# A two-layer transformer on one core: score groups placed together, two key blocks weighted together, and DMA issues moved

## The chip, the cores and the metric

One Trainium2 chip, one core of it. The metric is device time in microseconds (us) of the whole program. TensorE is called PE here, its weight loads PEld, VectorE is DVE, ScalarE is ACT, GpSimd is POOL, and SyncE, which issues nearly all DMAs, is SP.

## The reference, cut to what matters

The input is x of 4 sequences x 512 tokens x 512 channels, float32. All of this is computed:

```
x = x + attn0(layernorm(x))      # 32 heads of 16 channels, full softmax, biases
x = x + ffn0(layernorm(x))       # one matrix, weights dequantized from codes and block scales, bias
x = x + attn1(layernorm(x))      # 32 heads of 16, rotary embedding, causal mask
x = x + ffn1(layernorm(x))       # three matrices of +1/-1 from bit masks, relu twice, scales
```

In both attentions scores = q k^T / 4, probs = softmax(scores), out = probs v, and then one output matrix. In layer 1 a query sees only keys at or before it, so of the four blocks of 128 keys the block k needs only the queries from 128*k on: 512, 384, 256 and 128 of them.

## The kernel before, in words

**Slots.** The attention is one long pipeline of 256 steps, called slots. A quad is four heads of one sequence; it takes four slots, one for each block of 128 keys, and k is the slot number modulo 4. Slots 0 to 127 are layer 0 and slots 128 to 255 layer 1. Each engine runs through the same slots in a list of its own (the functions called slot, one for each engine); semaphores join the lists. Eighteen slots ahead of slot 0 and some thirty behind slot 255 (LAST is 257) hold dense work alone.

**What a slot does for attention.** PE computes four tiles of transposed, shifted scores (st, line 1251, function shifted_tile), one for each head, in two PSUM banks st0 and st1. ACT takes the exponential of each into probs in SBUF (lines 1125 and 1118, exponentials); in layer 1 a slot with k of 2 or 3 has two heads in one bank and is called joined. In layer 1 POOL then sets the masked half of the diagonal block to zero (L855 and L856, mask). One slot later PE multiplies probs with v and sums over the four key blocks in the bank o (L1268, weigh). After the fourth block ACT copies that bank out (L1108, copy_out), between its first two and its last two exponentials of the slot with k of 0.

**Maxima.** Six slots ahead (LEAD is 6) PE computes plain scores in two groups a slot (L1233, score_pair with i of 0 and 1), and DVE takes their row maxima (L919 in layer 0, L915 in layer 1, pair_max). A group of the next slot can't start before DVE has read the same group of this one. When a quad is complete, DVE splits its maxima (L928, L930), PE transposes them in the slot with k of 2 (L1278, max_transpose), ACT copies them (L1100, copy_max), and SP writes them in two small DMAs of 4 KB beside q (L631, place_max). The next quad's first shifted tile waits for both. In the slot with k of 3 PE waits for that copy ahead of its first score group. The transposes write the bank of the first score group, so they come behind DVE's maxima of that group (the first half of its slot).

**Reciprocals of the sums.** v carries a column of ones, so bank o also holds the sums of the exponentials. SP stores them (L638), reads them back spread over partitions (L650), DVE takes reciprocals (L1067), and SP stores those (L658, store_recs). The list sums_slots gives the slots of the last three, counted from the quad's first. DVE's reciprocal of quad v waits for the landing of the store of quad v-1.

**Dense work.** Behind the attention work of each slot PE does a part of a unit: T (transposes of the normalized tile, L1310), Q, K, V, O, F (three passes of a split product, L80 to L82), H and Y (two passes, L1352, L1353, L1359, L1360). list_units lays them out in advance. Where too little is there, fillers (L1299) keep PE at work. In layer 0 all units use one bank d, so a unit can start only when DVE or ACT has emptied it from the one before. In slots with k of 2 DVE takes the first group's maxima ahead of emptying that bank. H needs its result split: ACT writes the high part, then POOL subtracts to give the low part (L799), except in the last stage, where DVE does.

**SP's list.** SP issues DMAs strictly in its own order and stops at each wait. In a slot: loads of attended values and reciprocals (L602, L610), loads of x (L583), spread sums (L650), q and k rows of a later quad (L624), stores of the q and k parts (L677), stores of x (L588), store_recs (L658), sums and attended values of the last quad (L638, L640, L644), place_max (L631), and weights (L687, L694).

## Time and profile before

| what | value |
|---|---|
| median of three runs | 1269.12 us (1264.49, 1269.12, 1270.38) |
| the profiled execution | 1264.68 us, span 1262.4 us |
| PE busy | 1198.5 us, 95% |
| DVE, ACT, POOL busy | 886.9 (70%), 655.5 (52%), 412.7 (33%) us |
| DMA | 172.01 MB moved, 48.5% of the 16 engines' span |
| mean granted clock of PE | 0.988 |
| slot 0, slot 128, last shifted tile | start at 63.2, 677.1 and 1203.5 us |

The span is the time from the first to the last instruction of the profiled execution. A group of instructions in the profile has its line, engine, operation, what it writes and reads (out<-in) and its count. A busy PE is not PE at its peak, as ends of matmuls are modelled. The granted clock is 1.0 at 2.4 GHz and 0.5 at 1.2 GHz.

### The profile page before, as it was taken

Reading aid. Unit: us, or ns where it says so; the run is one execution under the profiler, and the core shown is the slowest. Engines: PE = TensorE matmul, PEld = TensorE weight load, DVE = VectorE, ACT = ScalarE, POOL = GpSimd, SP = SyncE. Lnnn points to the kernel's source line nnn. Section 1 sums busy time; section 2 is a strip of 40 time slices with the busy share of each in tenths; the row PEclk is TensorE's granted clock in tenths of the full one; section 3 lists DMA queues with packets and bytes.
Section 4 is the critical chain, followed back from the end, with each engine's and each line's share of the span. In section 5 each row is a group of like instructions: output and inputs, shape, how many; then the busy total and the mean of one; then the engine's idle time right before and its main releaser. Section 6 shows DMA issues by size and latency. Waiting matters only on the chain.

```text
span 1262.4 us, 20708 instructions
## 1 busy us (share of the span) xinstructions
PE 1198.5 (95%) x6941; PEld 668.1 (53%) x6941; DVE 886.9 (70%) x1988; ACT 655.5 (52%) x1273; POOL 412.7 (33%) x585
## 2 busy tenths in 40 slices
PE   6999999999999999999999998999979999989988
PEld 4645555555545545455455554555535555555556
DVE  5675856767887768767677875887758577567343
ACT  3165655656664566555655443544435645645523
POOL 1142532103330153212421334454235543433410
PEclk9999999999999999999999998999989999989999
DMA  6756565486433662345632466344565363363220
GB/s 209 235 141 193 160 180 168 123 264 166 117 95 88 192 186 64 85 127 174 174 85 73 119 182 190 87 113 127 170 180 126 79 182 80 79 172 71 78 86 34
DMA packets 136596, 172.01 MB, mean 136 GB/s; under 512 B 31124, under 2 KB 61460, under 8 KB 136492
## 3 DMA queue, kind: packets, MB, share of 16 engines
q1 hardware_dynamic: 136492, 170.70, 48.5%
q8 instruction: 56, 0.92, 0.3%
q14 instruction: 48, 0.39, 0.1%
HBM read 93.01 MB, written 76.55 MB: 134 GB/s over the span
## 4 chain that ended last, share of the span: by engine, by line
PE 76%; DVE 7%; DMA 5%; issue 3%; SPq 3%; ACT 3%; POOL 1%; DVEq 0%; ACTq 0%
PE st L1251 14%; PE o L1268 12%; PE d L80 8%; PE d L81 7%; PE d L82 7%; PE s L1233 7%; PE s L80 3%; DVE row_max L919 2%; PE s L1278 2%; PE s L81 2%; PE s L82 2%; DMA recs_dram<-recs 2%; ACT probs L1125 2%; PE d L1299 2%; PE d L1310 2%
## 5 line engine op out<-in xcount | busy, mean ns | idle before, releaser
L1125 ACT ACTIVATE probs<-st 128x512 f32<-128x512 f32 (+1 forms) x768 | 404.6, 582 | 310.8 <-PE st L1251 309.6
L919 DVE TENSOR_REDUCE row_max<-s 128x2 f32<-128x1024 f32 x256 | 305.2, 1212 | 51.5 <-PE s L1233 50.8
L1251 PE MATMUL st<-q_rows,k_rows 50*128 50x512 f32 (+3 forms) x1024 | 323.8, 415 | 10.5 <-DMA q_rows<-max_rows 4.0
L915 DVE CUSTOM_DVE_ANT_0 s<-s,const 128x128 f32<-128x128 f32 (+3 forms) x512 | 239.8, 514 | 108.4 <-PE s L1233 107.7
L1233 PE MATMUL s<-k_rows,q_rows 48*128 48x512 f32 (+3 forms) x1024 | 295.4, 402 | 16.1 <-DVE row_max L915 13.6
L1251 PEld LDWEIGHTS st<-q_rows,k_rows 50*128 50x128 f32 x1024 | 144.9, 185 | 252.1 <-ACT probs L1125 170.2
L1268 PE MATMUL o<-probs,v_all 128*17 128x512 f32 (+3 forms) x2048 | 229.6, 520 | 0.7 <-POOL probs L856 0.7
L1233 PEld LDWEIGHTS s<-k_rows,q_rows 48*128 48x128 f32 x1024 | 137.6, 186 | 23.8 <-DVE row_max L915 14.3
L855 POOL TENSOR_TENSOR gate<-const 128x1 f32<-128x1 f32 x128 | 25.7, 201 | 236.6 <-ACT probs L1125 166.2
L80 PE MATMUL d<-w_hi,xT_hi 128*128 128x512 f32 x216 | 91.4, 423 | 4.7 <-DVE xT_lo L1035 3.9
L1118 ACT ACTIVATE probs<-st 128x256 f32<-128x256 f32 (+1 forms) x128 | 57.9, 485 | 63.6 <-issue 44.0
L80 PE MATMUL d<-xT_hi,w_hi 128*128 128x512 f32 x200 | 85.0, 425 | 4.4 <-DVE xT_lo L964 2.5
L82 PE MATMUL d<-w_hi,xT_lo 128*128 128x512 f32 x216 | 85.0, 394 | 0.0
L81 PE MATMUL d<-w_lo,xT_hi 128*128 128x512 f32 x216 | 85.0, 393 | 0.0
L804 POOL TENSOR_TENSOR stage_lo<-tmp,stage_hi 128x512 fp32r<-128x512 f32 x32 | 40.4, 1283 | 133.6 <-ACT stage_hi L1158 133.6
L856 POOL TENSOR_SCALAR_AFFINE_SELECT probs<-probs 128x512 f32<-128x512 f32 x128 | 81.7, 639 | 0.0
L81 PE MATMUL d<-xT_lo,w_hi 128*128 128x512 f32 x200 | 79.1, 395 | 0.0
L82 PE MATMUL d<-xT_hi,w_lo 128*128 128x512 f32 x200 | 78.8, 394 | 0.0
L778 POOL TENSOR_SCALAR var_eps<-mean_var 128x1 f32<-128x1 f32 x64 | 17.9, 279 | 183.7 <-DVE mean_var L945 183.5
L915 DVE DVE_READ_ACCUMULATOR2_ANT row_max<- 128x1 f32 x512 | 72.3, 141 | 0.0
L1268 PEld LDWEIGHTS o<-probs,v_all 128*17 128x17 f32 x2048 | 34.0, 95 | 71.8 <-issue 69.6
L819 POOL TENSOR_TENSOR xa<-xa,bias 128x512 f32<-128x512 f32 x32 | 41.9, 1315 | 74.9 <-DMA xa<-in_L_attn_x 55.9
(172 smaller groups left out, 1794.0 us busy)
## 6 DMA issues: line engine op xcount, KB each, us to landing
q_rows<-qk_parts SPq DMA_DIRECT2D x128, 192.0 KB, 3.5
k_rows<-qk_parts SPq DMA_DIRECT2D x128, 192.0 KB, 4.4
qk_parts<-stage_hi SPq DMA_DIRECT2D x32, 512.0 KB, 2.9
qk_parts<-stage_lo SPq DMA_DIRECT2D x64, 256.0 KB, 4.0
att_dram<-o_rows SPq DMA_DIRECT2D x64, 256.0 KB, 2.9
qk_parts<-stage_hi SPq DMA_DIRECT2D x64, 256.0 KB, 4.1
xa<-in_L_attn_x SPq DMA_DIRECT2D x32, 256.0 KB, 4.1
tmp<-att_dram SPq DMA_DIRECT2D x31, 256.0 KB
```

Of the source, the lines that this page charges most:

```text
L80: pe.matmul(out, lhs_hi, rhs_hi, start=first, stop=False)
L81: pe.matmul(out, lhs_hi, rhs_lo, start=False, stop=False)
L82: return pe.matmul(out, lhs_lo, rhs_hi, start=False, stop=last)
L819: pool.tensor_tensor(xa[:, u.n, :], xa[:, u.n, :], bias[:, n, :], ALU.add).then_inc(signal, 1)
L856: pool.affine_select(diagonal, diagonal, [[0, QH], [1, P]], ALU.is_ge, 0.0, base=0, channel_multiplier=-1).then_inc(masked, 1)
L915: masked_max = dve.tensor_tensor_reduce(s_of, s_of, mask[:, T - n:T], 1.0, NEG, ALU.add, ALU.max, row_max[:, v % 2, qt, head:head + 1])
L919: dve.reduce_max(row_max[:, v % 2, qt, heads], scores(layer, i)[:, :, 0:n], AX_X).then_inc(s_max, 1)
L1118: act.activation(probs[:, i % 2, pair:QH:2, q0:T], both[:, :, 0:T - q0], ACT.Exp, scale=SCALE)\
L1125: act.activation(probs[:, i % 2, h, q0:T], st_bank[h % 2][:, q0:T], ACT.Exp, scale=SCALE)\
L1233: mm = pe.matmul(scores(layer, i)[:, place, 0:n], q_rows[at:at + QK_ROWS, v % 3, pair, qt * P:(qt + 1) * P], k_rows[at:at + QK_ROWS, v % 3 ...
L1251: pe.matmul(st_bank[h % 2][:, into], k_rows[at:at + MAX_ROWS, v % 3, h // 2, k * P:(k + 1) * P], q_rows[at:at + MAX_ROWS, v % 3, h // 2, q ...
L1268: mm = pe.matmul(o_bank[32 * h:32 * h + HD + 1, q0:T], v_all[:, gb % 3, k, 8 * g + QH * quad + h, :], probs[:, i % 2, h, q0:T], start=k == ...
```

## The change

- sums_slots: the reciprocals of a quad are stored at its slot 11 where that was 13.
- probs_place: layer 1 keeps probs in two buffers by quad instead of by slot: k of 0, 2 and 3 in one, k of 1 in the other. k of 3 lies at the front of the buffer, so that k of 2 and 3 stand side by side. The exponentials of k of 0 wait for one weighing less (i - 2 where it was i - 1).
- weigh: in layer 1 PE doesn't weigh k of 2 in the slot after it, but one slot later, together with k of 3.
- slot of PE: from slot 122 on (CAUSAL) both score groups stand ahead of the weighing in every slot; before, that was so for k of 2 and 3 alone.
- slot of PE: the transposes of the maxima come first only where the slot is before 122 and holds a unit that is not T. Otherwise they come behind the fillers and behind a whole T, or behind the first quarter of another unit, or last.
- slot of SP: in layer 1 the stores of the output (Y) and the loads of x come behind place_max. The first three loads of x in the last stage are one slot earlier (LAST - 2).
- hurried: the low parts of H in the last but one stage are made by DVE instead of POOL, and DVE does them behind the first group's maxima.

```diff
--- before.py
+++ after.py
@@ -229,9 +229,7 @@
 
     if v == QUADS - 1:
         return 5, 6, 7
-    if v == QUADS - 9 or v > QUADS - 4:
-        return 7, 8, 9
-    return 7, 10, 11 if v + 1 in (QUADS - 9, QUADS - 3) else 13
+    return (7, 8, 9) if v == QUADS - 9 or v > QUADS - 4 else (7, 10, 11)
 
 
 SUMS_AT, RECS_AT, RECS_OUT_AT = ({4 * v + sums_slots(v)[i]: v for v in range(QUADS)} for i in range(3))
@@ -256,6 +254,16 @@
 def of_step(i):
 
     return i // (STEPS // 2), i // BATCH % B, i % BATCH // 8, i // QT % 2, i % QT
+
+
+def probs_place(i):
+
+
+    layer, _, _, _, k = of_step(i)
+    if not layer:
+        return i % 2, 0
+    base = i // QT % 2
+    return (1 - base if k == 1 else base), (0 if k == QT - 1 else k * P)
 
 
 def joined(i):
@@ -280,7 +288,7 @@
         return u.slot - 5
     if u.kind == "O":
         if u.stage == len(STAGES) - 1:
-            return LAST - 1 if u.n < QT - 1 else LAST + 4
+            return LAST - 2 if u.n < QT - 1 else LAST + 4
         return u.slot - (1 if u.layer else 6)
 
 
@@ -338,7 +346,7 @@
 
 def hurried(u):
 
-    return u.stage == len(STAGES) - 1
+    return u.stage >= len(STAGES) - 2
 
 
 def low_by_vector(u):
@@ -715,7 +723,8 @@
                     if s == LAST + 3:
                         load_recs(UNITS[LAST_GROUP])
                     for u in X_AT[s]:
-                        load_x(u)
+                        if u.layer == 0:
+                            load_x(u)
                     if s == FIRST - 2:
                         load_w0(0)
                         load_w0(1)
@@ -753,7 +762,7 @@
                     if s in ROWS_AT:
                         load_rows(ROWS_AT[s])
                     for u in DONE_AT[s - 1]:
-                        if u.kind in "FY":
+                        if u.kind == "F":
                             store_x(u)
                     if s in RECS_OUT_AT:
                         store_recs(RECS_OUT_AT[s])
@@ -761,6 +770,12 @@
                         store_attended(s // QT - 1)
                     if s % QT == 2 and 0 <= s + 2 < STEPS:
                         place_max((s + 2) // QT)
+                    for u in DONE_AT[s - 1]:
+                        if u.kind == "Y":
+                            store_x(u)
+                    for u in X_AT[s]:
+                        if u.layer == 1:
+                            load_x(u)
                     if s + 2 in PIECE_AT:
                         load_piece(PIECE_AT[s + 2])
 
@@ -850,7 +865,8 @@
 
                 def mask(i):
                     q0 = i % QT * P
-                    diagonal = probs[:, i % 2, :, q0:q0 + P]
+                    buf, at = probs_place(i)
+                    diagonal = probs[:, buf, :, at:at + P]
                     pool.wait_ge(exp_done, QH * i + QH)
                     pool.tensor_tensor(gate[:, i % 2:i % 2 + 1], zeros[:, 0, 0:1], zeros[:, 0, 1:2], ALU.add)
                     pool.affine_select(diagonal, diagonal, [[0, QH], [1, P]], ALU.is_ge, 0.0, base=0,
@@ -1056,10 +1072,11 @@
                     for u in DONE_AT[s - 1]:
                         if u.kind != "H":
                             evacuate(u)
-                        elif hurried(u):
-                            low_of_hidden(u)
                     if 0 <= s + LEAD < STEPS and not early:
                         pair_max(s + LEAD, 0)
+                    for u in DONE_AT[s - 1]:
+                        if u.kind == "H" and hurried(u):
+                            low_of_hidden(u)
                     if s in RECS_AT:
                         v = RECS_AT[s]
                         dve.wait_ge(sums_in, 16 * (v + 1))
@@ -1110,19 +1127,22 @@
                 def exponentials(i, pair):
                     layer, _, _, _, k = of_step(i)
                     q0 = k * P if layer else 0
+                    buf, begin = probs_place(i)
+
+                    left = i - 2 if layer and k == 0 else i - 1
                     if joined(i):
                         both = st_bank[pair][:, :].rearrange("p (u t) -> p u t", u=2)
                         act.wait_ge(st_tile, QH * i + pair + 3)
                         if pair == 0:
-                            wait(act, pv_done, i - 1)
-                        act.activation(probs[:, i % 2, pair:QH:2, q0:T], both[:, :, 0:T - q0], ACT.Exp, scale=SCALE)\
+                            wait(act, pv_done, left)
+                        act.activation(probs[:, buf, pair:QH:2, begin:begin + T - q0], both[:, :, 0:T - q0], ACT.Exp, scale=SCALE)\
                            .then_inc(exp_done, 2)
                         return
                     for h in (2 * pair, 2 * pair + 1):
                         act.wait_ge(st_tile, QH * i + h + 1)
                         if h == 0:
-                            wait(act, pv_done, i - 1)
-                        act.activation(probs[:, i % 2, h, q0:T], st_bank[h % 2][:, q0:T], ACT.Exp, scale=SCALE)\
+                            wait(act, pv_done, left)
+                        act.activation(probs[:, buf, h, begin:begin + T - q0], st_bank[h % 2][:, q0:T], ACT.Exp, scale=SCALE)\
                            .then_inc(exp_done, 1)
 
                 def evacuate(u):
@@ -1254,6 +1274,7 @@
                 def weigh(i):
                     layer, b, g, quad, k = of_step(i)
                     q0, v, gb = (k * P if layer else 0), i // QT, layer * B + b
+                    buf, begin = probs_place(i)
                     if k == 0:
                         wait(pe, o_copied, v)
                     if i == 0:
@@ -1266,7 +1287,7 @@
                         pe.wait_ge(exp_done, QH * i + QH)
                     for h in range(QH):
                         mm = pe.matmul(o_bank[32 * h:32 * h + HD + 1, q0:T], v_all[:, gb % 3, k, 8 * g + QH * quad + h, :],
-                                       probs[:, i % 2, h, q0:T], start=k == 0, stop=k == QT - 1, skip_group_check=True)
+                                       probs[:, buf, h, begin:begin + T - q0], start=k == 0, stop=k == QT - 1, skip_group_check=True)
                     mm.then_inc(pv_done, 1)
 
                 def max_transpose(v):
@@ -1377,33 +1398,41 @@
                         score_pair(j, 0)
                     if 0 <= s < STEPS and not beside:
                         shifted_tile(s, 1)
-                    if together and j < STEPS:
+
+                    both = together or CAUSAL <= s
+                    if both and j < STEPS:
                         score_pair(j, 1)
                     if 0 < s <= STEPS:
-                        weigh(s - 1)
+                        layer, _, _, _, k = of_step(s - 1)
+
+                        if layer and k == QT - 1:
+                            weigh(s - 2)
+                        if not (layer and k == QT - 2):
+                            weigh(s - 1)
                     if 0 <= s < STEPS and not together:
                         shifted_tile(s, 2)
-                    if 0 <= j < STEPS and not together:
+                    if 0 <= j < STEPS and not both:
                         score_pair(j, 1)
                     if 0 <= s < STEPS and not together:
                         shifted_tile(s, 3)
 
 
                     turn = s % QT == 2 and 0 <= s + 2 < STEPS
-                    if turn and (s < CAUSAL or not CHUNKS[s]):
+                    if turn and s < CAUSAL and any(UNITS[c[0]].kind != "T" for c in CHUNKS[s]):
                         max_transpose((s + 2) // QT)
                         turn = False
                     if s in FILL_AT:
                         filler(*FILL_AT[s])
                     for idx, begin, end in CHUNKS[s]:
-                        if turn and UNITS[idx].kind != "T":
-                            dense(UNITS[idx], begin, begin + 1)
-                            begin = begin + 1
                         if turn:
+                            first = end if UNITS[idx].kind == "T" else begin + 1
+                            dense(UNITS[idx], begin, first)
                             max_transpose((s + 2) // QT)
-                            turn = False
+                            turn, begin = False, first
                         if begin < end:
                             dense(UNITS[idx], begin, end)
+                    if turn:
+                        max_transpose((s + 2) // QT)
 
                 pe.wait_ge(const_in, 16)
                 for s in range(FIRST, END + 1):
```

## Rows read from the trace of the kernel before

**Rows 1.** page, part 4, the chain that ended last by engine (shares of the span)
```profile
PE 76%; DVE 7%; DMA 5%; issue 3%; SPq 3%; ACT 3%; POOL 1%; DVEq 0%; ACTq 0%
```

**Rows 2.** what DVE waited for at line 1067: releaser, us in total, times
```profile
  DMA recs_dram<-recs: 31.4, 9
```

**Rows 3.** timeline of DVE: start us, us, engine, line, op, out<-in, idle before
```profile
771.62 0.25 DVE L1067 RECIPROCAL recs<-sums 128x16 f32<-128x16 f32 x1 [6.89 <-DMA recs_dram<-recs]
...
935.63 0.25 DVE L1067 RECIPROCAL recs<-sums 128x16 f32<-128x16 f32 x1 [8.09 <-DMA recs_dram<-recs]
```

**Rows 4.** chain of waits in order of time, 745 to 776 us: start, us, what
```profile
764.85 6.68 DMA recs_dram<-recs
```

**Rows 5.** windows, one quad each: length, PE, PEld, DVE, ACT, POOL busy, PEclk, DMA, GB/s
```profile
740.40:755.70 15.30, 15.18 (x101) 8.50 (x100) 12.18 (x41) 7.66 (x16) 3.88 (x9) 1.00 0.69 200
755.70:777.70 22.00, 15.82 (x95) 7.32 (x94) 11.01 (x39) 7.86 (x16) 10.95 (x15) 0.86 0.67 211
...
918.40:942.70 24.30, 16.87 (x98) 8.34 (x97) 11.10 (x39) 7.88 (x16) 8.71 (x15) 0.79 0.70 199
...
1087.10:1103.20 16.10, 15.83 (x102) 9.38 (x102) 9.28 (x36) 9.90 (x20) 7.18 (x12) 1.00 0.39 90
1103.20:1123.10 19.90, 16.38 (x105) 9.79 (x104) 13.70 (x42) 8.29 (x17) 6.88 (x11) 1.00 0.63 194
1123.10:1142.50 19.40, 18.85 (x108) 11.46 (x108) 14.59 (x49) 7.77 (x16) 6.93 (x16) 0.82 0.52 117
```

**Rows 6.** timeline of SP, 1095 to 1130 us
```profile
1115.78 0.51 SPq L588 DMA_DIRECT2D out<-xa  x1
1116.33 1.37 SPq L631 DMA_DIRECT2D q_rows<-max_rows  x2
```

**Rows 7.** timeline of PE, 1122 to 1124 us
```profile
1123.06 0.74 PE L1251 MATMUL st<-q_rows,k_rows 50*128 50x512 f32 x1 [3.38 <-DMA q_rows<-max_rows]
```

**Rows 8.** timeline of PE, slots 155 (k of 3), 156 (0) and 157
```profile
790.61 0.63 PE L1268 MATMUL o<-probs,v_all 128*17 128x256 f32 x8
791.16 0.50 PE L80 MATMUL s<-w_hi,xT_hi 128*128 128x512 f32 x1
...
793.46 0.49 PE L1251 MATMUL st<-q_rows,k_rows 50*128 50x512 f32 x1
...
794.10 0.41 PE L1268 MATMUL o<-probs,v_all 128*17 128x128 f32 x8
...
795.12 0.50 PE L1251 MATMUL st<-q_rows,k_rows 50*128 50x512 f32 x1
795.55 0.39 PE L1299 MATMUL d<-const 128*128 128x512 bf16 x1
...
797.62 1.05 PE L1268 MATMUL o<-probs,v_all 128*17 128x512 f32 x8
```

**Rows 9.** timeline of ACT in slot 156
```profile
793.99 1.08 ACT L1125 ACTIVATE probs<-st 128x512 f32<-128x512 f32 x2 [2.52 <-PE st L1251]
794.96 0.61 ACT L1108 ACTIVATE o_rows<-o 128x512 f32<-128x512 f32 x1
```

**Rows 10.** timeline of POOL in slot 156
```profile
796.76 0.64 POOL L856 TENSOR_SCALAR_AFFINE_SELECT probs<-probs 128x512 f32<-128x512 f32 x1
```

**Rows 11.** timeline of PE and DVE in slots 62 and 63 of layer 0
```profile
364.50 0.68 DVE L964 TENSOR_TENSOR xT_lo<-d,xT_hi 128x512 fp32r<-128x512 f32 x1
...
364.73 0.60 PE L1278 MATMUL s<-const,max_parts 128*8 128x128 f32 x4 [0.78 <-DVE row_max L919]
...
365.24 0.66 PE L1310 MATMUL d<-const,tmp 128*128 128x128 f32 x4
...
366.10 0.50 PE L1233 MATMUL s<-k_rows,q_rows 48*128 48x512 f32 x2
```

**Rows 12.** timeline of SP, a place_max ahead of the quad at 755.7 us
```profile
752.21 1.40 SPq L631 DMA_DIRECT2D q_rows<-max_rows  x2
```

**Rows 13.** timeline of PE in slot 247
```profile
1173.81 0.50 PE L1352 MATMUL s<-w_hi 128*128 128x512 f32 x1 [0.71 <-POOL w_lo L799]
```

## The prediction, made before the changed kernel was run

> **What bounds the kernel now.** I read the page first. PE carries the chain of waits that ended last [rows 1], and it is busy nearly all the time, so what counts is PE's own work and the places where it stood still. Next I asked who made DVE and PE wait. DVE's reciprocals waited for stores of earlier reciprocals, nine times and 31.4 us [rows 2]; the two longest were 6.89 and 8.09 us [rows 3]. In the chain one such store needs 6.68 us to land [rows 4], behind large transfers. Then I cut layer 1 into quads [rows 5]. The quad at 740.4 takes 15.3 us and the one at 1087.1 takes 16.1, at full clock. The quads at 755.7 and 918.4 take 22.0 and 24.3 us with mean granted clocks of 0.86 and 0.79, so PE was at 1.2 GHz in a part of them, behind its standstill. The pair at 1103.2 and 1123.1 takes 19.9 and 19.4; there PE waited 3.38 us for the maxima written beside q [rows 7], whose DMA SP issued at 1116.33 behind a store of x at 1115.78 [rows 6]. Last I read one quad on PE, ACT and POOL instruction by instruction [rows 8 to 10], and the slot with k of 2 in layer 0 [rows 11].
>
> **Store of the reciprocals two slots earlier.** It is issued at slot 11 of its quad instead of 13; the next quad's reciprocal comes at slot 14. Three slots of 3.5 us or more lie between instead of one, against a landing of 6.68 us. The DVE waits should all go, except the ones in the tail, where the slots are the same. Over a plain 15.3 us the quads at 755.7 and 918.4 lose 6.7 and 9.0 us [rows 5]. For the other seven waits, 31.4 - 6.89 - 8.09 = 16.4 us of DVE, DVE's slack hides most; between 0 and 10 us I take 3.5.
>
> **Stores and loads of x behind place_max.** Two transfers of 256 KB and more no longer stand ahead of the maxima at 1116.33. The pair at 1103.2 and 1123.1 costs 19.9 + 19.4 - 2 x 16.1 = 7.1 us over plain quads [rows 5], standstill and slow clock together. The x is needed only by DVE at the end of an O unit, a slot or more later; moved behind one wait it should be in time. If not, DVE stops ahead of maxima and PE a slot later, at the landing of one x load, some 3 to 6 us once.
>
> What is late next in these three places is the maxima's own DMA. It has to land between SP's issue, just behind ACT's copy, and the next quad. At 752.21 it was issued 3.5 us before the quad at 755.7 [rows 12], and PE had no wait. Behind the stores of q and k parts a small store took 6.68 us [rows 4]; the maxima there now come due about 2.9 us after their issue, so I let PE wait 1.7, 2.0 and 0.9 us in the three places, 4.6 together (bounds 0 and 3 x 3.4, the wait of rows 7). Sum: 6.7 + 9.0 + 7.1 - 4.6 = 18.2 us, and 3.5 for the rest.
>
> The Trainium skill (DMA: Bandwidth & Descriptors, Queues, rings and completion order) says that each DMA engine consumes the descriptors of a ring in ring order. By that rule only transfers moved from ahead of the maxima help, and the part stores still ahead of them keep their price; by a fixed landing as in rows 12, nothing would be left of the 4.6 us and the sum below would be 4.6 us better. Rows 4 and 7 speak for the rule.
>
> **Two key blocks weighted together, both score groups first (31 quads of layer 1).** In the slot with k of 3 the weighing stands from 790.61 to the next matmul at 791.16 [rows 8], 0.55 us that go. They come back in the slot with k of 0. There PE now spends 795.55 - 793.46 = 2.09 us before its dense work. But in this stretch it isn't full: ACT's first two exponentials end at 793.99 + 1.08 = 795.07 [rows 9] and the last shifted tile starts at 795.12 [rows 8], so PE is waiting for ACT. The new order puts the second score pair (0.33 us, two 512-column matmuls in two row groups) and the 256-column weighing (two blocks of 0.24) ahead of the third tile. Tile, scores and second tile take 794.10 - 793.46 = 0.64; scores 0.33; weighing 0.48 + 0.36; the last two tiles side by side 0.33: 2.14 us, against 2.09. So the block of k of 2 is weighted in time that ACT cost anyway. With k of 1, where the same matmuls stand in another order, I take a gain of 0.07. A quad is shorter by 0.55 - 0.05 + 0.07 = 0.57 us; 31 make 17.7. Where ACT was later (quads with H units) PE had 0.15 us more of waiting, some 1 us over all: 18.5 us.
>
> Against it: ACT's copy of bank o must now wait for the longer weighing, so it starts about 2.0 us into the slot instead of 794.96 - 793.46 = 1.50 [rows 9]; the last two exponentials and POOL's mask move with it. The mask ended at 796.76 + 0.64 = 797.40 and the weighing began at 797.62 [rows 8, 10]: 0.22 us of slack, plus 0.17 by which the second score pair moves that weighing. In short slots (3.55 us) 0.1 to 0.2 us are missing, in slots of 4.3 us none. Nine short ones: 1.5 us (bounds 0 and 31 x 0.5). The first score pair with k of 0 and 1 also needs DVE's maxima of the slot before about 1 us sooner; DVE is done in time in all but a few slots. Value 17.0 us, range 5 to 20.
>
> The slot with k of 3 is 0.55 us shorter, so every place_max has about 2.9 us instead of 3.5 [rows 12]. Bounds: no wait, and 31 x 0.55 = 17 us; I take 2.0, since windows under 3 us exist already where little dense work stands.
>
> **The transposes of the maxima later.** This speaks against the change. In slot 62 the transposes wait for DVE until 364.73, then the T unit starts at 365.24, because only at 364.50 + 0.68 = 365.18 has DVE emptied bank d [rows 11]. So the transposes stand in time in which T couldn't run. Turned round, T still starts at 365.24, the transposes follow at 365.24 + 0.54 = 365.78, 1.05 us later, ACT's copy too, and the first score group of the next slot, at 366.10 just behind that copy, too. In-order PE loses all of it. Ten slots of layer 0 have T with k of 2: in five (2, 18, 34, 62, 94) the bank comes free as late as here, 1.05 each; in five (54, 58, 86, 90, 118), where ACT's copy had to wait for exponentials anyway, I take 0.70. Together 8.7 us. From slot 122 on five slots (122, 126, 166, 198, 242) hold fillers and a T; there the shift is T's 0.54 us: 2.7. Slots 150 and 190 have six fillers ahead now, 1.4 us, of which 0.75 exceeds the slack of the copy: 1.5. Slots 78 and 110, with two fillers, gain and lose nothing, as the copy sets the next score group either way. Sum 12.9 us of loss; bounds 0 (if the order only fills waits) and 16.
>
> **Low parts of H on DVE, loads of x a slot earlier.** PE waited 0.71 us for POOL's low part in slot 247 [rows 13] and about as long in slot 250. DVE does it in about 0.7 us instead of 1.28, but stands behind ACT's high part with its second maxima queued behind; slack there is a few tenths. Gain 1.2, bounds -2 and 2.5. In the tail x was there before it was needed: 0.
>
> **Sum.** 18.2 + 3.5 + 17.0 - 2.0 + 1.2 - 12.9 = 25.0 us. From the profiled 1264.7 us that makes 1239.7. The median before is 4.4 us above that execution; such late landings vary from run to run and most are gone, so I add a little and say 1241 us, against 1269.12.
>
> **Rivals.**
> First, the maxima's DMA becomes the bound (slower than before). Place: the first shifted tile of each quad. The window shrinks to 2.9 us everywhere; if landings took 2.9 + x, PE would lose 31x us. From x of 0.8 on the gain of 25 is gone, and at rows 7's landing of over 6 us some quads drop to the slow clock as well: about 1285 us. For it: rows 4 and 7. Against: at a DMA share of 0.69 to 0.67 [rows 5] the maxima of rows 12 were in time at 3.5 us. Chance 5%.
> Second, the merging gains little, since ACT, the mask or DVE takes the place of PE's waits: 5 us instead of 17, 1253 us. For it: the mask's slack of 0.22 us. Against: ACT is busy half of the time. Chance 15%.
> Third, the stalls are replaced, not removed: PE gets 8 of 18 us, as the maxima land late behind the part stores and the clock drops all the same: 1251 us. Chance 15%.
> Fourth, the later transposes cost nothing, because DVE and not PE paces these slots: 1241 - 11 = 1230 us. For it: DVE's maxima are late in just these slots. Against: the heavy slots behind them are PE's. Chance 17%.
> That the edits don't do what they say: 3%, near 1266 us.
> The forecast itself has 45%, with 1234 to 1249.
>
> **Chances.** A change under 0.5% (6 us) can't be told from none here. Faster by more: 0.92; within it: 0.03; slower: 0.05. The range of 8 in 10 is 1228 to 1257 us.
>
> **What would show it.** Right: no wait of line 1067 outside the tail; quads at full clock in places of the two long ones, about 15 us each; slots with k of 3 shorter by 0.55 us and slots with k of 0 unchanged; weighing of k of 0 waiting for the mask by tenths. Layer 0 (614 us from slot 0 to slot 128) longer by about 6 us, 9 to 10 lost at T slots and 3 won. Wrong: a layer 0 that is shorter, PE waiting for the maxima's DMA in most quads, or slots with k of 0 longer by 0.5 us.

## The result and the profile after

The changed kernel takes 1257.26 us, median of 6 runs (1252.79 to 1259.4), against 1266.7 us of the kernel before in the same comparison (1264.49 to 1270.38). The ratio is 0.9919, 95% interval 0.9894 to 0.9943: 0.8% faster, about 10 us. The forecast was 1241 us with a range of 1228 to 1257, so the direction was right, the gain was less than half of the 25 us forecast, and the time lies at the edge of the range, just outside it.

The profiled execution took 1257.8 us (before 1264.7), with a span of 1255.9 us (before 1262.4). By the first shifted tile of slots 0, 128 and 255, layer 0 went from 614.0 to 630.2 us, layer 1 from 526.2 to 504.7, and the tail from 59.1 to 58.6. The forecast had layer 0 longer by 6 us. It is longer by 16.2.

Windows of the profile after, one quad each: length, PE, PEld, DVE, ACT and POOL busy, granted clock of PE, DMA share, GB/s.

```profile
62.30:79.50 17.20, 16.38 (x78) 6.68 (x78) 13.15 (x18) 10.52 (x20) 9.77 (x9) 0.70 0.38 91
...
515.30:534.30 19.00, 17.38 (x93) 7.75 (x92) 13.91 (x19) 10.62 (x20) 7.98 (x8) 0.86 0.24 63
534.30:556.30 22.00, 21.61 (x111) 10.86 (x110) 15.09 (x20) 10.83 (x20) 0.00 (x0) 0.88 0.28 65
753.60:768.30 14.70, 14.54 (x100) 8.36 (x100) 11.15 (x39) 7.78 (x16) 3.31 (x9) 1.00 0.72 215
768.30:787.70 19.40, 13.63 (x92) 6.47 (x92) 10.13 (x41) 7.88 (x16) 11.75 (x15) 1.00 0.78 241
787.70:804.10 16.40, 16.37 (x98) 9.61 (x99) 11.10 (x42) 7.89 (x16) 7.75 (x13) 0.90 0.39 107
926.80:944.00 17.20, 14.24 (x95) 7.04 (x95) 10.13 (x41) 7.88 (x16) 10.00 (x15) 1.00 0.84 255
```

The quad at 753.6 answers to the first of [rows 5]: 14.70 us where it was 15.30, so 0.60 less, where the forecast had 0.57. The quad at 768.3 answers to the 22.0 us one. It takes 19.4, and the one behind it 16.4 where its counterpart took 15.8 (slots 152 to 155, from 777.7 to 793.5 us). The two are 2.0 us shorter, of which the merging's 0.57 a quad makes 1.1: of 5.0 us forecast net for this place, 0.9 came. The quad at 926.8 (24.3 us in [rows 5]) takes 17.2, which is a gain of 7.1; with the quad behind it, and without the merging's share, this place won 6.2 us of 7.0 forecast. The quads of slots 232 and 236 take 33.3 us where they took 39.3. In layer 0 the quads at 62.3 and 515.3 show mean granted clocks of 0.70 and 0.86. In the profile before the same quads had the full 2.4 GHz and took 13.4 and 15.8 us; here PE ran at 1.2 GHz in a part of them.

What DVE's reciprocals waited for in the profile after (releaser: us, times), which answers to [rows 2]; then PE's shifted tiles, before and after, by the page of the profile (busy us, mean ns, idle before them in all, and the part of it that ended with the maxima's DMA):

```profile
L1084 DVE RECIPROCAL recs<-sums x64: 234/243/254, 114.3 to 1205.3; 128x16 f32<-128x16 f32 x64
its engine sat idle before it (us, times) until:
  DMA recs_dram<-recs: 9.6, 3
```

```profile
L1251 PE MATMUL st<-q_rows,k_rows 50*128 50x512 f32 (+3 forms) x1024 | 323.8, 415 | 10.5 <-DMA q_rows<-max_rows 4.0
```

```profile
L1271 PE MATMUL st<-q_rows,k_rows 50*128 50x512 f32 (+3 forms) x1024 | 307.1, 424 | 11.3 <-DMA q_rows<-max_rows 8.3
```

The same for PE's score groups, matmuls and weight loads together, before and after:

```profile
  DVE row_max L915: 27.9, 6
  DMA k_rows<-qk_parts: 5.0, 8
```

```profile
  ACT max_rows L1117: 7.5, 20
  DVE row_max L935: 6.9, 11
  DVE row_max L931: 5.9, 10
  DMA k_rows<-qk_parts: 3.7, 4
```

The 31.4 us of DVE waiting for stores of reciprocals are 9.6; the three waits left (at 1092.7, 1191.2 and 1205.3 us) belong to quads whose slots in sums_slots weren't changed. Two waits of PE grew: the one for the maxima's DMA from 4.0 to 8.3 us, and the one for ACT's copy of the maxima from none to 7.5 us in 20 places, which is the later place of the transposes. The waits for DVE's maxima fell from 27.9 to 12.8 us, and those for rows of k from 5.0 to 3.7. (Each DMA of the maxima moves 8 KB; the 4 KB said above are wrong.) Three places of the timeline of PE after, the first in slot 94 of layer 0, the others in slots 150 and 152:

```profile
527.33 0.66 PE L1331 MATMUL d<-const,tmp 128*128 128x128 f32 x4 [1.28 <-DVE xT_lo L980]
527.82 0.60 PE L1299 MATMUL s<-const,max_parts 128*8 128x128 f32 x4
529.19 0.79 PE L1253 MATMUL s<-k_rows,q_rows 48*128 48x512 f32 x2 [0.34 <-ACT max_rows L1117]
...
777.92 0.71 PE L1253 MATMUL s<-k_rows,q_rows 48*128 48x128 f32 x4 [1.41 <-DMA k_rows<-qk_parts]
...
787.73 0.50 PE L1271 MATMUL st<-q_rows,k_rows 50*128 50x512 f32 x1 [3.50 <-DMA q_rows<-max_rows]
```

In slot 94 the order is T, transposes, next score group, each behind a wait, as the forecast drew it from [rows 11]. Directly behind it, from 529.2 us, the clock is granted low for 10.2 us. In slot 152 PE stands for 3.50 us until the maxima land (forecast 1.7), and a wait of 1.41 us for rows of k in slot 150, which had no term, comes ahead of it.

### The profile page after: what moved, and what is told of

It is laid out like the page before. It is cut to its first block and busy times, and to the rows that moved or that the text cites. A ratio compares the mean times of both kernels' runs of the same rounds, so it can differ in the third digit from the quotient of the medians.

```text
span 1255.9 us, 20681 instructions
## 1 busy us (share of the span) xinstructions
PE 1190.8 (95%) x6914; PEld 668.5 (53%) x6941; DVE 878.7 (70%) x1996; ACT 659.4 (53%) x1273; POOL 407.1 (32%) x577
## 5 line engine op out<-in xcount | busy, mean ns | idle before, releaser
L1271 PE MATMUL st<-q_rows,k_rows 50*128 50x512 f32 (+3 forms) x1024 | 307.1, 424 | 11.3 <-DMA q_rows<-max_rows 8.3
L1253 PE MATMUL s<-k_rows,q_rows 48*128 48x512 f32 (+3 forms) x1024 | 281.6, 400 | 11.2 <-ACT max_rows L1117 7.5
L1271 PEld LDWEIGHTS st<-q_rows,k_rows 50*128 50x128 f32 x1024 | 137.4, 187 | 249.7 <-ACT probs L1145 155.0
L1253 PEld LDWEIGHTS s<-k_rows,q_rows 48*128 48x128 f32 x1024 | 131.7, 188 | 20.8 <-issue 7.2
L871 POOL TENSOR_TENSOR gate<-const 128x1 f32<-128x1 f32 x128 | 28.4, 222 | 251.5 <-ACT probs L1145 174.4
L1289 PEld LDWEIGHTS o<-probs,v_all 128*17 128x17 f32 x2048 | 37.6, 96 | 80.9 <-issue 69.9
L793 POOL TENSOR_SCALAR var_eps<-mean_var 128x1 f32<-128x1 f32 x64 | 17.2, 269 | 176.3 <-DVE mean_var L961 176.1
```

The lines of the kernel that those rows point to most:

```text
L1253: mm = pe.matmul(scores(layer, i)[:, place, 0:n], q_rows[at:at + QK_ROWS, v % 3, pair, qt * P:(qt + 1) * P], k_rows[at:at + QK_ROWS, v % 3 ...
L1271: pe.matmul(st_bank[h % 2][:, into], k_rows[at:at + MAX_ROWS, v % 3, h // 2, k * P:(k + 1) * P], q_rows[at:at + MAX_ROWS, v % 3, h // 2, q ...
L1289: mm = pe.matmul(o_bank[32 * h:32 * h + HD + 1, q0:T], v_all[:, gb % 3, k, 8 * g + QH * quad + h, :], probs[:, buf, h, begin:begin + T - q ...
```

## Experiments

Each is compared with the kernel before in 5 rounds. "The base" is e1. In e9, e13 and e14 part of a load is left out, so these three compute another output; they are there to measure, not to be used. The two theories that the first four runs weigh are the forecast's mechanism with late maxima (A) and what each expectation names against it.

**e1: the transposes back in their old place.** All else of the change stays.

```diff
-                    if turn and s < CAUSAL and any(UNITS[c[0]].kind != "T" for c in CHUNKS[s]):
+                    if turn and (s < CAUSAL or not CHUNKS[s]):
                         max_transpose((s + 2) // QT)
```

> The changed kernel with the transposes of the maxima where the kernel before has them; all other edits stay. Theory A (the later transposes cost layer 0 about 9 us of PE time in ten T slots and some more by the slow clock that follows, and layer 1 about 4): about 1242 us, layer 0 back to 612 to 614 us from slot 0 to slot 128 with no stretch at 1.2 GHz in it, layer 1 about 500. Rival B (layer 0 grew for another reason, such as other landing times of DMAs): layer 0 stays near 625 to 630 and the time near 1255.

Measured: 1245.08 us, ratio 0.9815 (0.979 to 0.984). Layer 0 takes 613.3 us, with no slow clock from slot 0 to 128 in its profile. The new place of the transposes costs 12.2 us of the change, and this version beats both kernels.

**e2: the new place of the transposes alone**, on the kernel before.

> The kernel before with the later transposes alone. Theory A: 1266.7 + 9 (layer 0) + 3 to 4 (layer 1) and 0 to 8 by the slow clock: 1279 to 1287 us; slots 18, 34, 62, 94 and the ones behind them 1.0 us longer together, 54, 58, 86, 90, 118 with theirs 0.7. Rival B (the edit is neutral alone, and the loss needs the other edits): 1264 to 1269.

Measured: 1279.14 us, ratio 1.0102 (1.0075 to 1.013), again 12.2 us. Quads with a T unit in the slot with k of 2 are longer by 1.0 or 0.7 us at full clock. Two stretches of low clock came in layer 0, at 369.8 us (10.2 us long, behind slot 62) and at 530.2 us (3.4 us long, behind slot 94); the changed kernel has one behind slot 94, too, and none behind slot 62.

**e3: only the store of the reciprocals earlier** (slot 11 instead of 13), on the kernel before.

> The kernel before with the reciprocals stored at slot 11 alone. Theory A (the DVE waits go, and the maxima's own DMA is late next in the same places): 6 to 10 us of the 15.7 us of the two long quads come back, with 1 to 3 elsewhere: 1255 to 1259 us; quads at slots 148 and 188 16 to 20 us long instead of 22.0 and 24.3. Rival B (all of the standstill was the reciprocals'): 1266.7 - 15.7 - 3 = 1248. Rival C (nothing, since the landing of the maxima takes the whole of the wait): 1266.

Measured: 1258.09 us, ratio 0.9927 (0.9908 to 0.9946), 8.9 us. The reciprocals' waits went where their slots had been moved, and PE stood for the maxima's DMA instead: 3.72 us at slot 152, 3.07 at 192, 3.31 at 236, each with 6.8 us of low clock at it. In the profile the quads at slots 148 and 152 are 0.9 us shorter together, those at 188 and 192 by 5.2; that is nearly all that the execution won (6.8 us).

**e4: only the merged weighing and both score groups first**, on the kernel before.

> The kernel before with the two key blocks weighted together and both score groups first, alone. Theory A (0.57 us a quad in layer 1, less 2 to 3 for maxima that land late): 1266.7 - 17.7 + 3 = 1252 us; slots with k of 3 shorter by 0.58, the others unchanged. Rival B (ACT's copy and the mask take half of it back): 1258 to 1260, with slots k of 0 or 1 longer by 0.2 to 0.3.

Measured: 1261.34 us, ratio 0.9951 (0.9934 to 0.9968), 5.6 us. Plain quads are shorter by 0.57 us, all of it in the slot with k of 3, which is theory A's pattern; the total, between the two, is nearer to theory B's. The waits that set the quads around slots 151 and 191 stayed, and take up what is won ahead of them. Timeline of PE in this run:

```profile
762.48 0.71 PE L1246 MATMUL s<-k_rows,q_rows 48*128 48x128 f32 x4 [1.37 <-DMA k_rows<-qk_parts]
...
772.30 0.69 PE L1246 MATMUL s<-k_rows,q_rows 48*128 48x384 f32 x2 [5.86 <-DVE row_max L925]
```

**e5: the score groups apart again**, on the base: `both = together` instead of `both = together or CAUSAL <= s`.

> The changed kernel with the transposes of the maxima in their old place (1245.1 us, the base of this set) and with the two score groups of the causal slots apart again, except where they were together before; the merged weighing stays. Theory A, the order itself is worth time: the slot with k of 3 stays 0.55 us short, but in the slot with k of 0 the second score group stands between the third and the fourth shifted tile again, so these two no longer run side by side; +0.3 us in 31 such slots, less 1 to 4 us from the standstills in slots 148, 150, 168, 185, 196, 219 and 229, which go: about 1251 us. Theory B, what the second score group costs by waiting for DVE's maxima a slot early outweighs its order: 1240 us.

Measured: 1243.2 us, ratio 0.9813 (0.9787 to 0.9838), not to be told from the base. Neither theory's number came. The 0.3 us in slots with k of 0 didn't come back (they differ by 0.00 in plain quads), so the fourth shifted tile waited for ACT anyway; slots 148, 168 and 188 got 0.57, 0.91 and 0.58 us shorter, and slot 192, which waits for the maxima, 1.5 longer, with 3.4 us of low clock at it. In this profile PE stood 3.63 us for rows of k at slot 150, and not for the maxima at slot 152. The order of the score groups earns nothing here; the 0.57 us of a quad is the merging's.

**e6: every block weighted in its own slot**, on the base: `weigh(s - 1)` alone instead of the two conditions.

> The same base (1245.1 us) with every key block weighted in the slot behind its own, as in the kernel before; the score groups stay together. Theory A: the 0.55 us in each slot with k of 3 comes back on PE, 31 times, 17 us, and the place of the maxima's DMA grows by as much, so the waits for it at slots 152, 192 and 236 shrink by 0.5 us each: about 1259 us. Theory B, the merging only moved waits to ACT's and DVE's side and to the mask: 1248 us.

Measured: 1252.61 us, ratio 0.988 (0.986 to 0.990), 7.5 us lost against the base, about as near to theory B (1248) as to A (1259). In 23 of the 32 quads of layer 1 the slot with k of 3 is longer by 0.53 to 0.60 us, 13 us together. In nine it isn't, and slots 148, 168, 185, 188 and 196 got shorter by 0.4 to 0.8: there DVE or a DMA sets the time, and PE, 0.57 us earlier, only waits longer.

**e7: the maxima of three quads in a DMA queue of their own**, on the base. ACT issues them behind its copy:

```diff
+                    if v in (38, 48, 59):
+                        act.wait_ge(max_copied, v + 1)
+                        for odd in range(2):
+                            at = HALF * odd + QK_ROWS
+                            act.dma_start(q_rows[at:at + PARTS, v % 3, :, :].bitcast(F32),
+                                          max_rows[odd * 4:odd * 4 + 4, :].bitcast(F32)).then_inc(max_in, 16)
```

> The same base (1245.1 us); in the three quads that begin at slots 152, 192 and 236 ACT issues the two DMAs of the maxima behind its own copy instead of SP, so they stand in another queue than the stores of the q and k parts. Theory A, the maxima land late because they stand behind the part stores in SP's queue: PE's standstills at these three slots (4.2, 2.6 and 1.2 us) fall under 0.5 us each and the slow clock behind them goes: 1236 to 1239 us. Theory B, the transfers share the 16 DMA engines and the memory whatever their queue: the standstills stay within 0.5 us, 1245 us.

Measured: 1245.71 us, ratio 0.9831 (0.9808 to 0.9855), nothing won. The page's list of queues (packets, MB, share) shows that the transfers did take another one, q10. The timeline of ACT's queue shows them issued right behind the copy, and PE's that it stood for them all the same, 4.67 us (4.16 in the base):

```profile
q1 hardware_dynamic: 136456, 170.65, 49.1%
...
q10 hardware_dynamic: 36, 0.05, 0.0%
```

```profile
764.51 1.89 ACTq L1123 DMA_DIRECT2D q_rows<-max_rows  x2
...
772.24 0.49 PE L1278 MATMUL st<-q_rows,k_rows 50*128 50x512 f32 x1 [4.67 <-DMA q_rows<-max_rows]
```

The waits at slots 192 and 236 were 1.87 and 2.37 us (2.61 and 1.19 in the base). How much such waits differ between executions, e10 and e12 show below. The DMA view of this run tells when the first of these transfers moved: nothing in q10 from the issue at 764.5 to 768.45 us (first line, the only data queue in that stretch), and all six packets from there to 769 us (second line):

```profile
q1 hardware_dynamic: 840, 1.04, 76.7%
```

```profile
q10 hardware_dynamic: 6, 0.01, 4.0%
```

So a transfer with nothing ahead of it in its own queue still began about 4 us late, and SP's queue order alone doesn't make the maxima late. What it waited for isn't shown, and as all three transfers from ACT fell into such stretches, no run shows how soon one starts elsewhere. The Trainium skill (DMA: Bandwidth & Descriptors, Issuing engines are not separate DMA queues) says that DMAs started by different engines run on the same 16 DMA engines and interleave there. This trace agrees as far as it goes: from 768.45 to 769 us the six packets of q10 stand among 70 of q1.

**e8: the new place only in slots without a unit**, on the base.

> The same base (1245.1 us) with the new place of the transposes only where the slot holds no unit (fillers alone, s of -2 among them); in slots with a T unit they stay ahead of it. Theory A, the slow clock of layer 0 belongs to the long standstill of the T slots: layer 0 takes 613.3 + 5 x 0.70 = 616.8 us, no slow clock between slots 4 and 128, 1249 us in all. Theory B, any later transposes bring the slow clock: layer 0 above 620 us, over 1252 us in all.

Measured: 1244.37 us, ratio 0.9816 (0.9794 to 0.9839), no change. The expectation counted wrongly: the five quads at 0.70 us hold a T, too, and they stayed at 0.00 here. So slots without a unit cost nothing, and the 12.2 us belong to those with a T. The low clock at slot 114 (behind a wait of 1.51 us for rows of k) shows that not every such stretch of layer 0 needs a late transpose.

**e9: the loads for the O units cut**, on the base.

```diff
+                    cut = 16 if CAUSAL < u.slot < STEPS else T
-                    sp.dma_start(attended_tiles(u)[0], vals).then_inc(at_in[m % 2], 16)
+                    sp.dma_start(attended_tiles(u)[0][:, 0:cut], vals[:, :, 0:cut]).then_inc(at_in[m % 2], 16)
```

> The changed kernel with the transposes in their old place (1245.1 us), and of the two loads of 256 KB for each O unit between slots 128 and 254 (the attended values and their reciprocals) only the first 16 of 512 columns are moved; the rest of these tiles is left as it was, so the output is another. All instructions and waits stay. Such pairs are issued at slots 147 and 148, 187 and 188, 230 and 231, one to three slots ahead of the three maxima that land late. Theory A, the maxima are late behind these loads, whatever their queue: the standstills at slots 152, 192 and 236 (4.2, 2.6 and 1.2 us) fall under 0.8 us each, the slow clock behind them goes: 1234 us, 1230 to 1238. Theory B, the stores of the q and k parts hold them up: slots 152 and 192 still stand for 2.5 us or more together, over 1241 us.

Measured: 1232.35 us, ratio 0.9728 (0.9706 to 0.975), 12.7 us better. Layer 1 takes 492.6 us (base 506.6). Slots 150, 192 and 236 have no wait over 0.8 us, slot 152 one of 2.01 instead of 4.16, and the low clock behind them is gone. The windows of the three quads of slots 148, 152 and 188, in the base and here:

```profile
751.80:771.30 19.50, 13.42 (x92) 6.38 (x92) 10.46 (x41) 7.99 (x16) 11.72 (x15) 0.99 0.84 248
771.30:789.00 17.70, 17.66 (x98) 10.48 (x98) 11.16 (x42) 7.88 (x16) 7.72 (x13) 0.82 0.33 89
911.70:928.70 17.00, 13.91 (x97) 6.94 (x97) 10.18 (x41) 7.88 (x17) 9.61 (x15) 1.00 0.84 259
```

```profile
751.80:767.50 15.70, 13.20 (x94) 6.38 (x94) 10.52 (x41) 7.87 (x16) 12.35 (x15) 1.00 0.77 207
767.50:782.30 14.80, 14.80 (x98) 8.92 (x98) 11.05 (x42) 7.77 (x16) 7.71 (x13) 1.00 0.39 77
906.50:920.80 14.30, 13.81 (x97) 6.94 (x97) 10.05 (x41) 7.87 (x16) 8.56 (x13) 1.00 0.78 215
```

All three quads are near a plain one now. The first two lines of each also price the slow clock: the quad of slot 152, whose PE work is the same, takes 17.70 us with 6.8 us of it at 1.2 GHz and 14.80 without. The DMA view tells how long a small load took that stands behind such a pair at slot 147; first in the run of e5, then here:

```profile
sums<-sums_dram SPq DMA_DIRECT2D x1, 8.0 KB, 8.4
```

```profile
sums<-sums_dram SPq DMA_DIRECT2D x1, 8.0 KB, 2.5
```

**e10: the maxima ahead of the part stores of their slot**, on the base (`place_max` moved ahead of `store_parts` where k is 2). As the trace shows, the edit doesn't do this at the places that matter.

> The same base (1245.1 us); in the slots with k of 2 of layer 1 SP issues the maxima ahead of that slot's stores of q and k parts; all else keeps its order. Up to three part stores of 256 KB stand behind the maxima then at slots 150 and 190, none at slot 234. Theory B, the stores hold the maxima up: each moved one is worth 0.7 us, the standstills at 152 and 192 go from 4.2 and 2.6 to 2 and 0.5 us, 1239 us. Theory A, the attended loads do: the standstills stay within 1 us, 1243 to 1246 us; if the parts then come too late for the rows of the next quads, up to 1250.

Measured: 1244.5 us, ratio 0.9819 (0.9795 to 0.9843), no change; PE stood 3.92 us at slot 152 and 3.56 at 192. But SP's timeline shows that all the stores of parts ahead of slot 152 are still issued ahead of the maxima, in the same order as in the base. Its last rows ahead of the maxima:

```profile
762.37 0.64 SPq L685 DMA_DIRECT2D qk_parts<-stage_hi  x1
763.05 0.61 SPq L685 DMA_DIRECT2D qk_parts<-stage_lo  x1
763.70 0.62 SPq L685 DMA_DIRECT2D qk_parts<-stage_hi  x1
764.42 0.62 SPq L591 DMA_DIRECT2D xa<-in_L_attn_x  x1
766.15 1.44 SPq L639 DMA_DIRECT2D q_rows<-max_rows  x2
```

These stores stand in the slots before, so there was nothing to move at slots 150, 190 and 234. In the whole run three part stores changed place with one pair of maxima, at slot 134 (705.37 us), where nothing was late. So this run says nothing about what the part stores cost. What it does show, as at the three places it is the base once more: the waits for the maxima differ by about 1 us between executions of the same order (3.92, 3.56 and none over 0.3 against 4.16, 2.61 and 1.19).

**e11: earlier reciprocals and x behind the maxima**, on the kernel before.

> The kernel before with two parts of the change: the reciprocals stored at slot 11 of their quad (alone: 1258.1 us), and stores and loads of x of layer 1 behind the maxima. Theory A, my term: the pair of quads around slot 236 gets 6.2 us back, 1252 us. Theory B, with the x out of the way the maxima there still land behind the attended loads: 1 to 3 us, 1255 to 1257 us.

Measured: 1257.18 us, ratio 0.9934 (0.9912 to 0.9955). That is 9.0 us against 8.9 with the reciprocals alone. The x's own 6.2 us never came in the comparison; in the profile the wait at slot 236 fell from 3.31 to 1.08 us, but in the versions with x behind the maxima it lies anywhere from none over 0.3 us (the changed kernel) to 2.75 (e12).

**e12: e5 and e10 together.**

> A version meant to be the fastest: the changed kernel with the transposes in their old place, the score groups of the causal slots apart as before (1243.2 us together), and the maxima issued ahead of the part stores of their slot. If the part stores count, 1238 us; if only the attended loads do, 1243 us; slower than 1245 if the rows of quads 38 and 48 come late behind the part stores that now wait for ACT's copy.

Measured: 1243.88 us, ratio 0.9829 (0.9806 to 0.9853). As e10's edit moves nothing at the three places, this is nearly e5 again (1243.2 us). PE stood 1.87, 2.38 and 2.75 us for the maxima at slots 152, 192 and 236, where e5's profile has none over 0.3, 1.89 and 1.78. So a single wait can differ by almost 2 us between executions of nearly the same order, and the times of whole runs are surer than it.

**e13 and e14: only one load of the pair cut**, the reciprocals in e13, the values in e14.

> The changed kernel with the transposes in their old place (1245.1 us), and of the load of the reciprocals for each O unit between slots 128 and 254, which sends each of 8 rows to 16 partitions, only 16 of 512 columns are moved; the attended values are loaded whole; the output is another. With both loads cut it took 1232.4 us. Theory A, the broadcast reads the same few rows over and over and holds the transfers up: 1232 to 1235 us, and a small load issued behind the pair at slot 147 lands after less than 4 us instead of 8. Theory B, two loads of 256 KB count alike: half of the 12.7 us, 1239 us. Theory C, the values do it: 1243 to 1246 us.

> The counterpart: the attended values cut to 16 of 512 columns, the reciprocals loaded whole; the output is another. Theory A (the broadcast): 1243 to 1246 us. Theory B (alike): 1239 us. Theory C (the values): 1232 to 1235 us.

Measured: 1231.07 us, ratio 0.9706 (0.9686 to 0.9727), and 1234.99 us, ratio 0.9725 (0.970 to 0.9749). Either one gives the whole gain of both. None of the three theories said so. In e13 PE stood 1.29 and 0.37 us for the maxima at slots 152 and 192; in e14 it still stood 2.23 and 1.41, with 6.8 us of low clock at the first, though the total is about that of e9. It fits a stretch in which the DMA engines have slightly more to move than time to do it, but that is an argument and not shown: both loads read 8 rows, and e16 bears on another reading.

**e15: the second pair a slot earlier**, and all pairs behind the rows loads of their slot, on e5, all data moved.

> Nothing left out. The changed kernel with the transposes in their old place and the score groups of the causal slots apart as before (1243.2 us), and from slot 128 on the pair of loads for the second O unit of a batch issued a slot earlier (slots 147, 187, 230 instead of 148, 188, 231), all of these loads behind the rows loads of their slot. The maxima then have the pairs 3 slots behind them instead of 2 and the rows are ahead: if it is the pair's own time that counts, the standstills at 150, 152, 192 and 236 shrink by about half, 1238 us; if the pair only moves the jam to the next transfers, 1243 us or more.

Measured: 1247.31 us, ratio 0.9833 (0.981 to 0.9856): no gain. There is no wait for the maxima over 0.3 us at slots 152 and 192 (e5: none over 0.3 and 1.89), and others took their place, as this timeline of PE shows (slots 151 and 191, then 236):

```profile
768.50 0.69 PE L1259 MATMUL s<-k_rows,q_rows 48*128 48x384 f32 x2 [1.19 <-DVE row_max L937]
...
924.10 0.44 PE L1259 MATMUL s<-k_rows,q_rows 48*128 48x384 f32 x2 [2.09 <-DVE row_max L937]
...
1104.61 0.49 PE L1277 MATMUL st<-q_rows,k_rows 50*128 50x512 f32 x1 [2.47 <-DMA q_rows<-max_rows]
```

**e16 and e17: the same bytes from 16 rows instead of 8**, on the base (e16) and on e5 (e17).

```diff
-                    sp.dma_start(attended_tiles(u)[1], of.unsqueeze(1).to_broadcast([8, HD, T])).then_inc(at_in[m % 2], 16)
+                    twice = rep_dram[m].rearrange("h c t -> (h c) t")
+                    sp.dma_start(attended_tiles(u)[1], twice.unsqueeze(1).to_broadcast([16, 8, T])).then_inc(at_in[m % 2], 16)
```

> Nothing left out. The changed kernel with the transposes in their old place (1245.1 us); for the O units up to slot 217 a small transfer (32 KB) writes each of the 8 rows of reciprocals twice into memory, three slots ahead, and the load then reads 16 rows, each sent to 8 partitions, instead of 8 rows, each sent to 16. The bytes into the tile are the same, the outermost size of the source is 16 instead of 8. Theory A, a transfer runs on as many of the 16 DMA engines as its outermost size allows: the load of the reciprocals takes half of its time, the small load behind the pair of slot 147 lands about 1.0 us sooner, and the standstills at slots 150, 152 and 192 lose about half: 1238 to 1240 us. Theory B, the engines are spread alike and the memory reads of the same rows are slow: nothing won, and the added transfers cost SP 0.6 us each: 1245 to 1247 us.

> Nothing left out. The same on the version with the score groups of the causal slots apart as before (1243.2 us). Theory A: 1236 to 1238 us. Theory B: 1243 to 1245 us.

Measured: 1244.11 us, ratio 0.9816 (0.9793 to 0.9839), and 1242.25 us, ratio 0.9789 (0.9766 to 0.9811). Theory A's gain didn't come: e16 equals its base, and PE stood 3.60 us at slot 152. The edit changes only the load of the reciprocals; the load of the attended values still reads 8 rows. e17 has the lowest ratio of the complete versions, 2.1% under the kernel before, but its interval overlaps that of e5. The windows of DMA work behind the pair of slot 147, first in e5, then in e16:

```profile
753.00:757.50 4.50, 4.29 (x39) 1.88 (x38) 3.19 (x14) 3.46 (x7) 4.50 (x6) 1.00 0.52 129
758.00:764.00 6.00, 2.37 (x16) 1.01 (x15) 1.71 (x6) 2.58 (x5) 2.81 (x5) 0.97 1.03 255
```

```profile
753.00:757.50 4.50, 4.17 (x35) 1.79 (x33) 2.76 (x12) 3.04 (x6) 3.99 (x6) 1.00 0.89 181
758.00:764.00 6.00, 4.14 (x32) 1.62 (x26) 2.38 (x13) 2.59 (x5) 3.40 (x6) 1.00 1.07 253
```

In e16 the engines are busier early (0.89 for 0.52), but the next six microseconds are full in both: 1.03 and 1.07, at 255 and 253 GB/s. In the base, with the old form of the load, a first window that lies alike reads 0.69, so what the form does to the spread isn't settled by these. That this form wins no time is shown.

The full stretch ends before the maxima land. In the base they were issued at 764.12 us, and PE stood for them from 767.2 to 771.3:

```profile
757.50:763.50 6.00, 4.37 (x32) 1.99 (x30) 2.61 (x14) 2.58 (x5) 3.09 (x6) 1.00 1.07 301
763.50:770.50 7.00, 3.68 (x20) 2.07 (x18) 3.88 (x12) 1.87 (x4) 3.45 (x4) 1.00 0.75 260
765.50:769.00 3.50, 1.68 (x7) 1.05 (x6) 2.75 (x9) 1.00 (x3) 2.20 (x4) 1.00 0.57 206
```

From 765.5 to 769.0 us little more than half of the engines' time is used, and still the maxima aren't there. A share near one half is also what e5 shows while the pair of loads with their 8 rows is moved (0.52). So an uneven backlog, with some of the 16 engines done and the others behind, fits as well as too much data does. e16 spread only one of the two loads and so doesn't refute it.

## Why the forecast missed

By its terms, in us of gain (the kernel before is near 1267 in all comparisons):

| term | forecast | measured |
|---|---|---|
| reciprocals earlier, x behind the maxima | 21.7 | 9.0 alone (e11) |
| merging and both score groups, with the shorter window of place_max | 15.0 | 5.6 alone (e4); merging 7.5, score groups about 0 in company (e6, e5) |
| low parts of H | 1.2 | not run alone; 1.9 in slots 247 and 250 of e6's profile, which has no merging |
| transposes later | -12.9 | -12.2 (e1, e2) |
| sum | 25.0 | 9.4 |

The rows don't add up to 9.4: what was measured alone makes about 4, and the parts win more in company. Without the transposes the forecast had 37.9 us of gain, and e1 measured 21.9. The missing 16 us are in the first two terms.

**The step that failed: what stands in the place of the removed waits.** The forecast took the waits for the reciprocals' stores as gone with all that they cost (6.7 and 9.0 us over plain quads, 3.5 elsewhere). Against that it set only PE's wait for the maxima at three places, 4.6 us, from a landing of about 6.7 us [rows 4] against a window of 2.9 us. It had nothing for the slow clock behind these waits and nothing for the rows of k. e3 shows the reciprocals by themselves: 15.5 us forecast (19.2 less 1.7 and 2.0), 8.9 measured. There PE stood for the maxima 3.72 and 3.07 us at slots 152 and 192, where 1.7 and 2.0 were forecast, with 6.8 us of low clock at each. At all three places it was 8.0 us in the base (4.16, 2.61 and 1.19) and 5.6 in the whole change (3.50 and 2.08), so there the wait alone was not far off the 4.6. The rest had no term. At slots 148 and 152 of the changed kernel 0.9 of 5.0 us came: of the 4.1 missing, 1.8 are the longer wait for the maxima, 1.4 the wait for the rows, and the other 0.9 fall beside the 3.4 us of low clock at 788.6. Removing a wait for one DMA there uncovers the next. This was the third rival, "the stalls are replaced", held at 15%.

**The cause of the lateness** is shown in part. The forecast leaned on the part stores ahead of the maxima in the ring, and cited the Trainium skill (DMA: Bandwidth & Descriptors, Queues, rings and completion order) for ring order. With the maxima alone in another queue nothing was won, and their packets began about 4 us after the issue (e7). What the part stores cost was not measured, since e10 moved none of them there; but with the loads for the O units cut and all part stores in place, the whole took 12.7 us less, and PE stood 2.01 us at slot 152 instead of 4.16 and not over 0.3 us at the other two (e9). Taking 256 KB out of each pair of these loads, or nearly all of both, gave 10 to 14 us (e9, e13, e14). No order of the whole data that was tried came under 1242 us. e13 is 37.9 us under the kernel before, as much as the forecast had counted without the transposes, but that is a coincidence: the cut itself spares more than the maxima's waits. With all data in place, neither the pair a slot earlier (e15) nor one load spread over 16 rows (e16) gave it. So the loads for the O units hold the maxima up. Whether they do it by their amount or by filling only a part of the engines, and how to carry all of them without the jam, stays open.

**x behind the maxima.** The 7.1 us read as the price of a store of x at 1115.78 [rows 6, 7] were mostly not its price. That pair of quads also holds loads for O units (slots 230, 231 and 233), and of 6.2 us net forecast for this term, 0.1 came in the comparison of e11 with e3. The wait there, 3.38 us before and 3.31 in e3, was still 1.08 in e11 with the x out of the way. Single profiles don't settle it: the quads of slots 232 and 236, 39.3 us before, take 33.3 in the changed kernel and 38.7 in e12, both with x behind the maxima.

**Merging.** The step itself was nearly right: 0.54 to 0.60 us less in the slots with k of 3 of plain quads, nothing in those with k of 0 (e4); the forecast's 0.07 us in the one with k of 1 didn't come. The size was wrong by its count. It was counted in 31 quads and pays in 23 (e6), not where DVE or a DMA sets the time. The price put on place_max's shorter window (2.0 us) came out at 1.0, waits of 0.53 and 0.49 us at slots 168 and 200. The second score group ahead of the weighing was worth nothing, where the forecast had its share of 0.07 us a quad, and it costs 0.6 to 0.9 us in slots where DVE is late (148, 168, 188).

**The transposes.** The term is right in size, -12.9 against -12.2, and one of its parts was not. At T slots the loss is as forecast: 1.00, 1.01 and 1.02 us where 1.05 was said, 0.68 to 0.72 where 0.70 was; slots 78 and 110 moved 0.43 us from one slot to the next, 0 in sum; slots 122 and 126 cost 0.47 and 0.45 for 0.54. Slots 150 and 190 were to cost 1.5 more, and e1 shows no such loss, as PE waits there anyway. Instead the low clock came in layer 0: quad 0 is longer by 3.7 us and quads 23 and 24 by 3.3 and 1.8. That, and the 3 us that the forecast said layer 0 would win elsewhere (e1's layer 0 is 0.7 us shorter), are why layer 0 grew by 16.2 and not by 6. In layer 1 the slots behind 166, 198 and 242 lost 0.41 to 0.43 us each where 0.54 was said. So the total came out near in part by luck: a slow clock that had no term, in place of losses that didn't come.

**Chances.** 0.92 on faster was borne out. The second and third rivals, priced one by one at 1253 and 1251 us, came together: a quad that a DMA paces keeps its time whatever PE wins in it. The range, which ended at 1257, had no room for both.

## What to carry to other kernels

Where several waits end late in one place, ask what transfers all of them stand behind before adding up their lengths: removing one uncovers the next. To tell a queue's order from its neighbours' load, move the late transfer to another queue, and cut the largest neighbour, in one run each. Before a run without an effect is read as an answer, look in its timeline whether the order of issues changed at all (e10). A saving per tile counts only in the tiles that this engine paces, so count these from the windows first.

## What the runs showed of the hardware

Transfers of 8 KB alone in ACT's queue (q10, 0.05 MB in all) landed no sooner than behind the others in SP's (q1, 170 MB): at slot 152 PE stood 4.67 and 4.16 us for them. The first had no packet moving for about 4 us after its issue, though nothing of its own queue was ahead. A second queue moved the issue, not the landing.

While the pair of loads was moved, the DMA engines were busy for 0.52 of their time at 129 GB/s, and then for 1.03 at 255 GB/s, and a small load behind the pair took 8.4 us (e5). In the base the share was 0.57 while PE stood for the maxima. A DMA share of one half over a stretch doesn't mean that a transfer in it gets through.

PE's clock fell to 1.2 GHz behind standstills of 1.3 us (slot 94, 10.2 us long) as well as behind ones of 3.5 us (slot 152, 3.4 us long): the length of the stop doesn't tell the length of the slow stretch. Nor does it tell whether one comes: the stop of 1.29 us at slot 62, the same in the changed kernel and in e2, was followed by full clock in the one and by 10.2 us of low clock in the other.
